# The gate's weights with their high and low halves side by side in one tile

**Profiler page.** The page is one execution under the profiler, slowest core; times in us unless marked ns, Lnnn a source line. Parts: engine busy times, 40 slices in busy tenths (PEclk is TensorE's granted clock), DMA queues, the critical chain, the costliest instruction groups (busy, mean ns, idle before and its releaser), DMA issues. The chain is left out here.

```text
span 771.3 us, 14860 instructions
## 1 busy us (share of the span) xinstructions
PE 683.6 (89%) x4399; PEld 476.2 (62%) x4417; DVE 442.2 (57%) x1017; ACT 291.9 (38%) x601; POOL 112.5 (15%) x144
## 2 busy tenths in 40 slices
PE   3579899998999899899999999994487999999997
PEld 2567577776777687687677775762373444444443
DVE  3276766675677657657558567442224555555554
ACT  2106554444345436435345444442022333333332
POOL 5500022112012102202101201212120000000000
PEclk9859589899989989989989998596678999999999
DMA  4667466766436525546635524164160212211220
GB/s 165 159 154 233 114 166 176 172 183 166 104 93 187 127 74 184 148 95 186 160 95 162 157 69 124 44 138 125 56 123 28 70 36 66 68 52 50 68 66 29
DMA packets 70983, 90.12 MB, mean 117 GB/s; under 512 B 13737, under 2 KB 47401, under 8 KB 70697
## 3 DMA queue, kind: packets, MB, share of 16 engines
q1 hardware_dynamic: 67512, 83.21, 38.4%
q0 software_dynamic: 2304, 6.29, 4.4%
q10 hardware_dynamic: 1136, 0.23, 0.2%
HBM read 60.48 MB, written 35.00 MB: 124 GB/s over the span
## 5 line engine op out<-in xcount | busy, mean ns | idle before, releaser
L645 ACT ACTIVATE probs<-ps 128x512 f32<-128x512 f32 x256 | 148.6, 597 | 146.5 <-PE ps L990 145.3
L864 DVE TENSOR_REDUCE mx<-ps 128x2 f32<-128x512 f32 x256 | 172.1, 684 | 52.4 <-PE ps L971 51.7
L971 PE MATMUL ps<-kst,qst 65*128 65x256 f32 x512 | 126.9, 335 | 12.1 <-DVE mx L864 6.2
L1143 PE MATMUL ps_h<-w,q_sg 128*128 128x512 bf16 x503 | 131.9, 383 | 6.0 <-PEq L78 5.6
L971 PEld LDWEIGHTS ps<-kst,qst 65*128 65x128 f32 x512 | 99.9, 216 | 57.2 <-issue 24.7
L990 PE MATMUL ps<-qst,kst 66*128 66x512 f32 x256 | 117.6, 461 | 10.0 <-ACT probs L645 8.8
L1194 DVE SCALAR_TENSOR_TENSOR hid<-ps_h,sc_in,up 128x256 bf16<-128x256 f32 x128 | 61.9, 484 | 87.1 <-ACT up L1184 86.2
L1184 ACT ACTIVATE up<-ps_h,sc_in 128x256 f32<-128x256 f32 x128 | 60.6, 474 | 120.2 <-PE ps_h L1143 119.6
L1143 PEld LDWEIGHTS ps_h<-w,q_sg 128*128 128x128 bf16 x512 | 49.9, 99 | 67.8 <-issue 10.5
L1003 PE MATMUL psa<-probs,v_st 128*32 128x256 f32 x1024 | 80.8, 440 | 1.2 <-ACT probs L645 1.2
L1161 PE MATMUL ps_o<-probs,hidT 128*128 128x512 bf16 x247 | 74.3, 380 | 1.4 <-DVE hidT L1200 0.8
(11 more groups left out here) (121 smaller groups left out, 1065.2 us busy)
## 6 DMA issues: line engine op xcount, KB each, us to landing
qst<-q_d SPq DMA_DIRECT2D x32, 384.0 KB
q_d<-q_sg SPq DMA_DIRECT2D x32, 256.0 KB, 2.7
a_d<-a_sb SPq DMA_DIRECT2D x32, 256.0 KB, 2.5
x_n<-in_x SPq DMA_DIRECT2D x8, 512.0 KB, 4.4
c_raw<-in_ctxT SPq DMA_DIRECT2D x8, 512.0 KB, 5.7
q_d<-q_sg SPq DMA_DIRECT2D x32, 128.0 KB, 3.8
a_dn<-a_d SPq DMA_DIRECT2D x16, 256.0 KB
a_lo<-r_d SPq DMA_DIRECT2D x16, 256.0 KB
```

The lines of the kernel that those rows point to most:

```text
L645: act.activation(probs[:, v % 8, :], ps2[v % 2][:, :, :].rearrange("p h q -> p (h q)"), ACT.Exp, scale=HD ** -0.5).then_inc(s_exp, 1)
L864: dve.tensor_reduce(mx[:, c % 2, 0:8 * NT].rearrange("p (h t) -> p h t", t=NT)[:, h:h + 2, w // 2], ps1[u % 2][:, :, :], AX_X, ALU.max)\
L971: last = pe.matmul(o[:, i, :], qst[0:ROW_MAX, c, h, t * P:t * P + P], kst[0:ROW_MAX, c, g % 2, :], start=(i == 0 or not masked), stop=not ...
L1143: last = pe.matmul(o, xb[:, t, c, :], w13[:, e, c, :], start=(c == 0), stop=(c == DC - 1))
```

**Timings so far.**

| | us |
|---|---|
| median of 3 runs | 767.57 |
| lowest, highest | 761.7, 770.72 |
| the profiled execution, whole | 773.21 |
| its span, first to last instruction | 771.3 |

**Computes.**

```python
x = x + tanh(g_xattn) * xattn(layernorm(x), ctx, masks, Wq, Wk, Wv, Wo, ...)     # 32 heads of 16, 8 groups
x = x + tanh(g_ffn)  * ffn(layernorm(x), gate, expert_bias, w1, w2, w3, shared_w1, shared_w2, shared_w3)

# in ffn, on xt = layernorm(x) as [2048, 512]:
scores = sigmoid(xt @ gate.T)                       # gate: [8 experts, 512]
_, sel = top_k(scores + expert_bias, 2)
# routed tokens, scaled by their score, go through bf16 experts; a shared expert in float32:
hs = silu(xt @ shared_w1.T) * (xt @ shared_w3.T)
out = hs @ shared_w2.T + routed experts
```

**Change tried.** The gate's two halves move into one tile `gate` of [128, 4 chunks, 2 halves, 8 experts]. For each chunk one product streams both halves (16 columns) against `x_hi` into 16 columns of PSUM, and a second streams the high half (8 columns) against `x_lo` and adds to the first 8 of them. A sequence's G is then 2 x 4 x 2 = 16 products. The PSUM tile holds, per token tile, 8 columns of hi by hi plus lo by hi, and 8 of hi by lo. DVE adds the two as it evicts them, with a `tensor_reduce` over pairs with a stride of 8 in place of the copy. The two operations that make the halves once per launch read and write them in runs of 8.

```diff
-        Gt = pair("Gt", DC * E)
+
+        gate = sb("gate", [P, DC, 2, E], F32R)
+        Gt = gate[:, :, 0, :], gate[:, :, 1, :]
...
-                [... (Gt, raw(DC * E, 7168)), ...]]
+                [... (Gt, raw(DC * E, 7168).rearrange("p (c e) -> p c e", c=DC)), ...]]
...
+        def full(w):
+            return w if w is Gt[0] or w is Gt[1] else w[:, :]
...
-                act.activation(w[hi][:, :], src, ACT.Copy).then_inc(s_whi, 1)
+                act.activation(full(w[hi]), src, ACT.Copy).then_inc(s_whi, 1)
...
-                    dve.tensor_copy(lg[:, :, :].rearrange("p t e -> p (t e)"), m[:, 0:NT * E]).then_inc(s_free, 1)
+                    both = m[:, 0:2 * NT * E].rearrange("p (t h e) -> p t h e", t=NT, h=2)
+                    dve.tensor_reduce(lg[:, :, :], both.rearrange("p t h e -> p t e h"), AX_X, ALU.add).then_inc(s_free, 1)
...
-                dve.tensor_tensor(w[lo][:, :], src, w[hi][:, :].bitcast(F32), ALU.subtract).then_inc(s_wlo, 1)
+                dve.tensor_tensor(full(w[lo]), src, full(w[hi]).bitcast(F32), ALU.subtract).then_inc(s_wlo, 1)
...
-                        last = split_mm(m[:, t * E:t * E + E], toks(x_hi, x_lo, t * P, t * P + P), cols(Gt, E, 0, E))
+                        at = 2 * t * E
+                        for c in range(DC):
+                            pe.matmul(m[:, at:at + 2 * E], x_hi[:, c, t * P:t * P + P],
+                                      gate[:, c].rearrange("p h e -> p (h e)"), start=(c == 0), stop=False)
+                            last = pe.matmul(m[:, at:at + E], x_lo[:, c, t * P:t * P + P], gate[:, c, hi], start=False,
+                                             stop=(c == DC - 1))
```

More of the change, by code:

```diff
@@ L244, in attention_phase @@
                 [(Wo, raw(DC * D, 2048))],
-                [(S2, raw(HC * D, 4096)), (Gt, raw(DC * E, 7168)), (S1, raw(DC * HID, 5120)), (S3, raw(DC * HID, 6144))]]
+                [(S2, raw(HC * D, 4096)), (Gt, raw(DC * E, 7168).rearrange("p (c e) -> p c e", c=DC)), (S1, raw(DC * HID, 5120)), (S3, raw(DC * HID, 6144))]]
         raws = [[WqT], [WoT], [s2T, gateT, s1T, s3T]]
```

**Outcome.** New time over old: 0.9896, so faster.

| | before | changed |
|---|---|---|
| median of 15 runs, us | 767.62 | 760.92 |
| lowest, highest | 759.24, 775.59 | 752.7, 764.01 |
| profiled execution | 773.21 | 760.92 |
| its span, mean granted clock | 771.3, 0.898 | 758.7, 0.915 |

The ratio is 0.9896 with a 95% interval of [0.9867, 0.9926]: the change makes the kernel 1.0% faster, 8 us of 768, where 2.2% was forecast. A second set gave 0.9916 [0.9876, 0.9956].

The account below looks back on a forecast made before the run. TensorE's work and clock were taken to bound the kernel. From the 767.57 us median, 7.2 us of spared products and 12.0 of clock (19.2) gave 748.4; 2.6 given back made 751 us, range 740 to 762.

Parts of the forecast that it names:

- What bounds the kernel: Inside the eight sequences TensorE's own work, with its length and its clock (1.00 or 0.50), sets the pace.
- The direct term: At the gate, 8 of 24 products go per sequence at 0.112 us each: 7.2 us over eight, all passed on.
- The worth of a long fall: Behind the first six gates, avoiding 6.4 to 6.8 us at clock 0.50 saves 2.7 us, between 2.2 and 3.3.
- D1's wait for D0's eviction: Sign behind the gate: this TensorE wait grows by some tenths of a microsecond where the clock stays up.
- The short fall: Behind the last two gates, about 3.3 us at clock 0.50; avoiding one was taken to save 1.2 us.
- The number of falls avoided: Of eight drops to clock 0.50 behind the gates, 5 avoided: four of the first six, one of the last two.
- gave back 2.6 us: Added to 748.4 us, since a median run was not known to have all eight falls; gives 751 us.
- the 12 us of the clock: Gain from falls avoided behind the gates: 4 x 2.7 + 1 x 1.2 = 12.0 us, bounds 0 and 23.
- The clock falls just as often: Rival: falls behind the gates stay, only the 7.2 us of spared products count; 760.4 us, chance 0.20.
- The rival of a wait that takes the gain: Behind the gate TensorE waits for g_lo or D0's eviction, falls remain; 765 to 768 us, chance 0.05.
- All falls gone: Rival: every fall behind the eight gates goes, 18.6 to 23 us plus 7.2; 738 to 742 us, chance 0.11.
- Slower: Rival: long falls move to weak places late in the sequences; five new ones give 777 us, chance 0.04.

Follow-up runs that it names:

- the widened series: Kernels with 16, 24 and 32 gate products per sequence, weights repeated along the columns with a stride of 0, on one chip: 755.11, 758.68 and 765.92 us.
- 24 widened products: Kernel before, its 24 gate products streaming 256 columns instead of 8, weights repeated with a stride of 0: 755.62 us (0.9794 of before), later 758.68 us (0.986).
- The widened kernel: Changed kernel, its 16 gate products streaming 256 and 128 columns through a stride of 0: 750.06 us (0.9716 of before), later 749.89 and 755.11 us.

**Why the prediction was wrong.**

**What bounds the kernel** was right: PE's work and its clock set the pace. A sequence with no fall takes 58.0 to 58.4 us with 16 narrow products, and PE's waits are those of before, but for D1's.

**The direct term** (7.2 us): count, pace and the reduction's 0.19 us were right. "I keep the whole 7.2" holds in the sequences without a fall (0.9 us each), while in the medians of the widened series about seven tenths of the products' own time arrive, that is 5 us. So 5 to 7 us of the 6.7 to 8.0 that were measured are direct.

**The worth of a long fall** (2.7 us, ends 2.2 and 3.3) was about right. From eviction to eviction, the kernel before with a long fall and nothing else, and 24 widened products with no fall:

```profile
277.30:338.70 61.40, 58.11 (x425) 45.29 (x425) 41.17 (x91) 27.48 (x58) 10.36 (x12) 0.94 0.50 138
```

```profile
333.90:392.20 58.30, 54.92 (x425) 43.53 (x424) 41.18 (x91) 27.36 (x58) 10.49 (x12) 1.00 0.54 146
```

Three such sequences of the one take 60.8 to 61.8 us, five of the other 58.1 to 59.0: 2.9 us between the means. In the changed kernel a long fall comes together with a short one later in both loop passes that have one (61.0 and 61.1 us against 58.0 to 58.4), so there it can't be priced alone. D1's wait for D0's eviction is there, as named, 0.29 us at full clock. The short fall was sized at 1.2 us; inside the loop it costs 0.3 to 0.8 (58.7 or 58.8 against 58.0 to 58.4).

**The number of falls avoided** is the step that failed, in two ways. "I take 5 falls of 8 avoided (bounds 0 and 8)" put the new gate midway between two patterns of the trace, and its two profiles show 1 and 4 avoided. Where a fall stays, it is often short (3.4 us for 6.8), a case that the prediction didn't have. And the other side of the difference was taken from one execution: all eight falls of the profile before were set as the state of every run. The prediction gave back 2.6 us for that; the runs of before, with mean clocks between 0.898 and 0.926, ask for more. In the second set the median clock is 0.9075 before and 0.908 changed, and there hardly anything of the 12 us of the clock is left. In the first set the changed kernel's median clock was 0.913; the clocks of before weren't recorded beside it (in the other sets they were 0.903 to 0.9075), so a few microseconds of clock may be in its 8.0 us. In the pair of profiles there are 7.6 us, but that pair compares a bad execution with a middling one. Whether an average execution of the kernel before has eight falls behind its gates stays open, and with it how far 16 narrow products are caught less often than 24.

**The rivals.** "The clock falls just as often", 760.4 us, gave the median within a microsecond, with a chance of 0.20; part of that is luck, since falls did go in both profiles. Its reason is half true: falls follow the gate still, but not for the reason that they have nothing to do with it. The Trainium skill's rule ("TensorE: Matmul & The Clock Gate", why this matters for kernels), which ties such drops to idle gaps of PE, was weighed there. The widened kernel decides between rule and rows: PE has no gap in either gate, the products start at 0.111 and 0.116 us, and only behind the narrow ones does the clock fall. Here columns count, not gaps alone. The short falls at 252.7 us before and 370.0 after do have an idle PE just ahead of them, for 1.2 and 1.0 us. The rival of a wait that takes the gain was wrong as a whole; D1's wait of 0.3 us is the part of it that is there. All falls gone: not by this change, but 0.972 to 0.982 of before, 750 to 755 us, once the columns are widened as well. Slower: no, though its mechanism is there in small.

**What to carry to other kernels.**

A run of matmuls with few columns, each with its own stationary load, costs twice: by its length, and by the lower clock that may come behind it. Before shortening such a run, try to widen it. Here products of 8 and of 256 columns start at the same pace (0.111 to 0.116 us), so the columns were nearly free. Repeating the moving operand with a stride of 0 brought 2.1 and 1.4% in two sets with all 24 products kept, saving a third of the products 1.0 and 0.8%, and both together 1.8 to 2.8% in three sets. And when a cost comes and goes between executions, a profile of one is no base for a sum: look first at the spread of times and mean clocks over all runs of the kernel before, and take a second profile, since the mean clock alone doesn't say where the falls are.

**What the hardware showed unexpectedly.**

- With PE busy all the time, at a pace of 0.11 to 0.12 us per product, the granted clock fell to 0.50 (1.2 GHz) behind gates of 8 and 16 columns (24 products of 8 columns: 8 of 8 gates in one profile; 16 products: 7 and 4 of 8 in two; 32 products: 8 of 8 in one). Behind gates of 256 and 128 columns it did not, in six profiles; the nearest fall inside the sequences came 4 us after an eviction.
- The fall can begin from 2 us before to 2 us after the last narrow product, and lasted 3 to 10 us.
- Products with a 128x128 stationary tile of their own start every 0.111 us with 8 and 16 columns, with 64 and 32, and with 256 throughout; 256 and 128 in turn start every 0.116 us.
- A TENSOR_REDUCE of 32 elements from PSUM with a stride of 8 takes 191 ns, the COPY of 16 took 175.
